# An attention loop in a new order on four engines, in a gated cross-attention and mixture-of-experts block

### What does this kernel compute?

```python
# attention of the LayerNormed tokens over the context
qh, kh, vh = proj(layernorm(x), Wq, bq), proj(ctx, Wk, bk), proj(ctx, Wv, bv)
scores = where(mask, einsum('bhqd,bhkd->bhqk', qh, kh) / 4, -10000.0)
attn   = softmax(scores, axis=-1)
x = x + tanh(g_xattn) * (einsum('bhqk,bhkd->bhqd', attn, vh) @ Wo.T + bo)
# mixture of experts on the LayerNormed result
h = layernorm(x); logits = h @ gate_w.T; top_v, top_i = top_k(logits, 2); p = softmax(top_v)
y = sum over e of weight(p, top_i, e) * ((silu(h @ wg[e].T) * (h @ wu[e].T)) @ wd[e].T)
out = x + tanh(g_ffn) * y
```

### What does the change do?

The order within `attend` is changed on GpSimd, ScalarE, TensorE and VectorE; the instructions themselves, their buffers and their waits stay. The code behind the loop, which drains the last tiles, is not touched.

```diff
--- before.py
+++ after.py
@@ -519,10 +519,10 @@
             def attend(t, u):
                 if has(t, 0) and has(t, 2):
                     fill(t, u)
+                if has(t, 4):
+                    scale(t - 4, u)
                 if has(t, 1):
                     subtract(t - 1, 1 - u)
-                if has(t, 4):
-                    scale(t - 4, u)
 
             fill(0, 0)
             fill(1, 1)
@@ -702,15 +702,15 @@
                 if has(t, 2):
                     for n in range(3):
                         probs(t - 2, u, n)
-                if has(t, 4):
-                    normalise2(t - 4, u)
-                if has(t, 1):
-                    exps(t - 1, 1 - u)
                 if has(t, 3):
                     out_t(t - 3, 1 - u)
                 if has(t, 4):
+                    normalise2(t - 4, u)
+                    copy_rows(t - 4, u)
+                if has(t, 1):
+                    exps(t - 1, 1 - u)
+                if has(t, 4):
                     route_t(t - 4, u)
-                    copy_rows(t - 4, u)
                 if r == 1 and has(t, 2 * GT):
                     chances(g - 2)
 
@@ -993,18 +993,18 @@
                     if r == 1 and has(t, 2 * GT):
                         pe.wait_ge(lg_copied, g - 1)
                     logits(t - 5, 1 - u, (r - 5) % GT)
+                if has(t, 3):
+                    out_t(t - 3, 1 - u)
                 if has(t, 0):
                     scores(t, u, b_scores, g - 1 if r == 2 and has(t, 2 * GT) else None)
-                if has(t, 4):
-                    route_t(t - 4, u)
                 if has(t, 3):
-                    out_t(t - 3, 1 - u)
+                    project_o(t - 3, 1 - u)
                 if has(t, 2):
                     if has(t, 3):
                         pe.wait_ge(on_done, t - 2)
                     values(t - 2, u, b_values)
-                if has(t, 3):
-                    project_o(t - 3, 1 - u)
+                if has(t, 4):
+                    route_t(t - 4, u)
 
 
             pe.wait_ge(pool_c, POOL_FIRST)
@@ -1371,12 +1371,12 @@
                     first_lo(t - 2)
                 if r == 0 and has(t, 2 * GT):
                     take_logits(g - 2)
+                if has(t, 3):
+                    residual(t - 3, 1 - u)
+                if has(t, 2):
+                    out_n(t - 2, u)
                 if has(t, 0):
                     maxima(t, u)
-                if has(t, 2):
-                    out_n(t - 2, u)
-                if has(t, 3):
-                    residual(t - 3, 1 - u)
                 if r == 0 and has(t, 2 * GT):
                     choose(g - 2)
```

### What does the profiler show before the change?

How to read it: one execution, slowest core, us unless ns; L and a number is a source line. 1 busy time by engine, 2 the same in 40 slices (tenths; PEclk the granted TensorE clock), 3 DMA queues, 4 the chain that set the end, 5 groups by cost and what they waited for, 6 DMA issues and landing times.

```text
span 520.8 us, 11137 instructions
## 1 busy us (share of the span) xinstructions
PE 468.9 (90%) x3340; PEld 431.5 (83%) x3341; DVE 335.6 (64%) x856; ACT 264.8 (51%) x586; POOL 205.2 (39%) x207
## 2 busy tenths in 40 slices
PE   0998989999999488999999999999999999999970
PEld 0565777787888388989999999999999999999960
DVE  4785776785877477458468468469468469454450
ACT  2544576565665464455356456456456356443430
POOL 6396545558777563123033033033133132132033
PEclk9999999999999689999999999999999999999995
DMA  8940000008111525956435435435535531331221
GB/s 276 340 138 1 1 0 2 2 11 321 75 42 53 138 103 138 331 69 178 111 45 172 115 45 169 112 44 169 116 44 169 118 41 12 37 36 20 32 24 16
DMA packets 64129, 50.34 MB, mean 97 GB/s; under 512 B 50304, under 2 KB 58368, under 8 KB 60768
## 3 DMA queue, kind: packets, MB, share of 16 engines
q1 hardware_dynamic: 53872, 22.91, 17.7%
q0 software_dynamic: 7488, 10.35, 10.5%
q10 hardware_dynamic: 2736, 16.68, 9.3%
HBM read 33.82 MB, written 16.62 MB: 97 GB/s over the span
## 4 chain that ended last, share of the span: by engine, by line
PE 47%; DVE 3%; DMA 3%; issue 3%; SPq 3%; POOL 1%; ACT 1%; DVEq 0%; POOLq 0%; ACTq 0%
PE ps L1078 31%; PE ps L1088 14%; PE ps L1101 2%; SPq L361 2%; DVE w_lo L1505 1%; DMA xs_t<-xs 1%; POOL xs L504 1%; DMA xs<-pad_rows 1%; POOL out L589 1%; DMA xs<-big,slot 1%; DVE ht L1484 1%; DMA meta_t<-xs 1%; DVE y L1498 1%; ACT sg L766 0%; ACT xt L757 0%
## 5 line engine op out<-in xcount | busy, mean ns | idle before, releaser
L1078 PE MATMUL ps<-xt,w_hi 128*128 128x282 f32 x1024 | 196.7, 296 | 6.0 <-ACT xt L757 2.2
L589 POOL DMA_INDIRECT out<-y,idx x48 | 74.4, 1551 | 228.5 <-DVE y L1498 220.7
L1078 PEld LDWEIGHTS ps<-xt,w_hi 128*128 128x128 f32 x1024 | 155.2, 191 | 8.6 <-ACT xt L757 3.2
L1088 PE MATMUL ps<-ht,w_hi 128*128 128x282 f32 x512 | 118.9, 293 | 0.8 <-DVE ht L1484 0.8
L1078 PE MATMUL ps<-xt,w_lo 128*128 128x282 f32 x512 | 108.7, 294 | 0.0
L1479 DVE TENSOR_TENSOR hid<-sg,ps 128x282 f32<-128x282 f32 x128 | 57.3, 447 | 65.5 <-ACT sg L766 64.0
L766 ACT ACTIVATE sg<-ps 128x282 f32<-128x282 f32 x128 | 52.0, 407 | 87.3 <-PE ps L1078 85.5
L1088 PEld LDWEIGHTS ps<-ht,w_hi 128*128 128x128 f32 x512 | 88.3, 189 | 1.5 <-DVE ht L1484 1.5
L1484 DVE TENSOR_TENSOR ht<-hid,ht 128x282 fp32r<-128x282 f32 x128 | 57.7, 451 | 38.5 <-ACT ht L770 36.4
L1078 PEld LDWEIGHTS ps<-xt,w_lo 128*128 128x128 f32 x512 | 82.4, 190 | 0.0
L770 ACT CAST ht<-hid 128x282 fp32r<-128x282 f32 x128 | 54.9, 429 | 45.2 <-DVE hid L1479 45.1
(11 more groups left out here) (163 smaller groups left out, 580.7 us busy)
## 6 DMA issues: line engine op xcount, KB each, us to landing
w_raw<-in_wg_t ACTq DMA_DIRECT2D x5, 1024.0 KB, 4.8
w_raw<-in_wu_t ACTq DMA_DIRECT2D x5, 1024.0 KB, 4.8
w_raw<-in_wd_t ACTq DMA_DIRECT2D x5, 1024.0 KB
xs_t<-xs SPq DMA_DIRECT2D x136, 36.0 KB, 2.2
xs<-pad_rows SPq DMA_DIRECT2D x12, 297.0 KB, 8.7
w_raw<-in_wg_t SPq DMA_DIRECT2D x3, 1024.0 KB, 7.4
w_raw<-in_wu_t SPq DMA_DIRECT2D x3, 1024.0 KB, 10.9
w_raw<-in_wd_t SPq DMA_DIRECT2D x3, 1024.0 KB
```

The lines of the kernel that those rows point to most:

```text
L589: pool.indirect_dma_start(out_rows, bass.IndirectOffsetOnAxis(ap=idx[0:TC, c:c + 1], axis=0), y[0:TC, c, :], None, bounds_check=NTOK - 1, ...
L1078: mm = pe.matmul(ps[2 * (i % 2) + m][:, 0:TR], lhsT=w[:, m, k * FI + i * P:k * FI + (i + 1) * P], rhs=xt[:, part, k, :], start=(k == 0 and ...
L1088: mm = pe.matmul(ps[4 + c][:, 0:TR], lhsT=w[:, 2, j * D + c * P:j * D + (c + 1) * P], rhs=ht[:, part, j, :], start=(j == 0 and part == 0 a ...
```

### How fast was the old version?

| what | value |
|---|---|
| time, median of 3 runs (lowest to highest) | 521.29 us (520.26 to 521.98) |
| the profiled execution: time, span | 522.45 us, 520.8 us |
| busy in the span: TensorE, VectorE, ScalarE, GpSimd | 90%, 64%, 51%, 39% |
| TensorE busy from 70 to 100 us | 27.28 of 30 us |
| TensorE busy from 100 to 160 us | 58.05 of 60 us |
| TensorE busy from 160 to 180 us, granted clock | 13.78 of 20 us, 0.81 |
| TensorE busy from 228 to 508 us (experts) | 274.86 of 280 us |

### What did the forecast say?

The prediction took TensorE to set the pace in the attention loop. Winning 4.5 us of residual waits and losing 1.7 us behind the loop made 2.8 us less: 518.5 us, range 515.5 to 521.8.

### Faster or slower?

Change in run time: +0.87%.

The changed kernel takes 527.01 us (median of 4 runs, 525.26 to 527.48) against 521.63 us: ratio 1.0087, 95% interval 1.0068 to 1.0106. It became slower, by under 1% but clear of the noise. The profiled execution has a span of 525.1 us against 520.8 us.

The account below looks back on a forecast made before the run.

Parts of the forecast that it names:

- TensorE's wait for the residual goes and gives 4.5 us: Attention loop: probabilities' transpose waits for the residual (7 waits, 4.5 us); projection and residual right behind the scores return nearly all.
- No work is added or dropped on any engine: Attention loop: the change only moves projection and residual right behind the scores, leaving every engine's amount of work the same.
- The late maximum is free within the loop: Row maximum starts 4.46 us after the scores, 2.5 later; exponential still about 1.5 us ahead of transposes two iterations on.
- Behind the loop 1.7 us are lost to the late maximum: After the last tile, GpSimd's subtraction and tile 12's scale move back 2.5 us, delaying the kernel's end by an estimated 1.7.
- The other side: Strongest way to slower: TensorE waits for the late exponential, about 0.4 us in each of 14 iterations, giving 524 us; slower 0.15.
- 518.5 us in all: Whole kernel: predicted time after 4.5 us won in the loop and 1.7 lost behind it, 2.8 us less; faster 0.62.

### Why was the prediction wrong?

**What it said.** 518.5 us instead of 521.3, faster: TensorE's 4.5 us of waits for the residual come back in the loop, and a later row maximum costs 1.7 us behind it. The kernel took 527.0 us against 521.6, 0.87% more.

**The main cause.** In the new order the row maxima are VectorE's last large work of an iteration, and GpSimd's subtraction (2.33 us, all of it reading SBUF) starts when they end. From tile 8 on VectorE has, twice in every four iterations, small work at just that point, the expert choice and the slot arithmetic. The first of its instructions that reads two tensors from SBUF beside the subtraction stands still until the subtraction has ended: 2.10 to 2.35 us instead of 0.2, five times, four of them in the loop. The masking of the next scores comes behind this work, and TensorE waits for what follows the masking. With the subtraction replaced by fills that keep GpSimd busy as long but read nothing, and all else in the new order, these instructions took 0.19 to 0.23 us, the loop from the scores of tile 2 to those of tile 15 fell from 105.4 to 98.7 us, and the kernel took 518.5 us, 0.76% less than the one before. The same replacement in the kernel before left it at 523.0 us against 522.5. So 6.7 us of the changed kernel's loop are due to the standstills.

The Trainium skill says so in "SBUF — State Buffer", section "Who interferes with whom": "A DVE instruction with two SBUF inputs contends with a GpSimd instruction that reads SBUF, not with one that only writes it", and the loser waits out the whole instruction. The runs agree on each point: 2.20 us beside the reading subtraction, 0.19 us beside the writing fill, and 1.13 us and then 0.96 us when the subtraction came in two halves.

**Point by point.**

- *TensorE's wait for the residual goes and gives 4.5 us.* The wait does go: in the new order without GpSimd's read none of it was left in the loop, and the loop was 4.3 us shorter than before (103.0 to 98.7). That the sizes agree so well is in part luck. Waits of 3.1 us for the normalised output came in its place, so that TensorE's idle time in the loop fell from 6.0 to 4.2 us only; the other 2.5 us are busy time of TensorE (97.0 to 94.5 us), which the prediction did not name and whose cause stays open. In the changed kernel eight of thirteen iterations are shorter, down to 7.26 us.
- *No work is added or dropped on any engine.* This is the step that failed. It let the sum put VectorE's extra time in the loop at nothing, and that cost was 6.7 us. The instructions are the same, but their durations were taken from the kernel before, where the subtraction ran beside output, residual and statistics, which have at most one SBUF input and take 0.42 to 0.48 us there. The change moved it beside others. VectorE's busy time grew from 335.6 to 343.9 us, 8.3 us, with not one instruction more.
- *The late maximum is free within the loop, as long as the exponential comes before the transposes.* Only the exponential was followed; it did come in time. The other path was missed: the transpose of the normalised output now stands ahead of TensorE's scores, which closes a second chain from score group to score group through VectorE (masking, residual, normalised output), beside the old one through the residual. A VectorE that is late with the masking, 107.02 us for scores that were ready at 103.86, hands its delay to TensorE. With the maxima alone put back into that chain, right behind the masking, the kernel took 543.9 us, and TensorE waited 10.6 us for the normalised output.
- *Behind the loop 1.7 us are lost to the late maximum.* This held, a little smaller. The maximum of the last tile came 2.0 us later behind its scores, where 2.5 was said, and the first matmul of the experts came 30.09 us after these scores instead of 28.74: 1.35 us. The standstill in the choice that runs there has no part in it, for without GpSimd's read it was 30.09 us as well; with the maxima alone put back behind the masking it was 28.42.
- *The other side.* The way to a slower kernel was given as an exponential that TensorE waits for in every iteration, 524 us. That wait did not come in the changed kernel. It came where the choice and the slot arithmetic were put ahead of the maxima to get them out of the subtraction's way: four waits, 8.1 us, and a time of 530.1 us.
- *518.5 us in all.* The new order without GpSimd's read took just that, 518.5 us. That the last digit agrees is chance: the profiled execution's expert stage was 1.0 us shorter there than in the kernel before (337.7 and 338.8 us from its first matmul to the end), and so it was with the same replacement in the kernel before. In the changed kernel the parts are 4.3 us won and 6.7 us lost in the loop, 1.4 us lost behind it and 0.5 us of difference ahead of it, 4.3 us more in all (spans of 525.1 and 520.8 us).

### What carries over to other kernels?

When work is moved in time, list what each long GpSimd instruction that reads SBUF will now run beside, and look there for VectorE instructions with two SBUF inputs: even a product of 32 columns then costs the rest of the GpSimd instruction. In these traces a standstill counts as busy time and no wait of VectorE names it; compare durations of the same instruction within a run (0.19 and 2.20 us) and busy totals for equal counts. And where an engine's order is changed, draw the chain from one iteration to the next that the new order closes, and give every engine on it its heaviest iteration, not the usual one.

### What did the hardware show that I had not expected?

- A VectorE instruction with one SBUF input and a scalar can stand still as well: the addition of 1.0 to four columns took 2.19 us beside the subtraction when the maxima were put back, and up to 0.97 us, to the end of the fill, beside a fill that only writes, where instructions with two inputs passed. The Trainium skill, in the same section of "SBUF — State Buffer", names copies, casts and tensor-scalar instructions as able to take the shared ports in a two-port mode; the run agrees, since a copy and a cast of eight columns took 0.55 and 0.44 us beside the next fill and 0.18 and 0.17 us elsewhere.
- Masking with a predicate, which reads its mask from SBUF and its scores from PSUM, did not notice the subtraction: 1.27 us for its two instructions at 122.89 us in the changed kernel, in the middle of a subtraction that began at 121.52.
- Splitting GpSimd's instruction shortens each standstill and not their sum: 2.20 us became 1.13 and 0.96, and the ratio went from 1.0087 only to 1.0062, with intervals that overlap.
